# Modulation in rows with the query half first, and top-k selections in three rounds of 10, 11 and 11 bits

### Which function is being tuned?

```python
mod = (_silu(L0_c) @ L0_wmod).reshape(B, 6, 1, -1)
sa, ca, ga, sb, cb, gb = (mod[:, i] for i in range(6))
h = _layernorm(x) * (1 + ca) + sa
q, k, v = silu(h @ Wq), silu(h @ Wk), h @ Wv        # rope on q and k, 16 heads of 16
out = (tril * (q @ k.T)) @ v * sigmoid(h @ Wg1 @ Wg2)
x = x + ga * (layernorm(out) * ln_w + ln_b) @ Wo
h = _layernorm(x) * (1 + cb) + sb
acts = gelu(h @ input_patterns.T).mean(over the sequence)       # 2048, the top 256 are kept
p = gelu(kept(acts) @ process_input_weights.T)                  # 1024, the top 128, softmax
o = gelu(softmax(top p) @ process_values @ output_input_weights.T)   # 2048, the top 256
x = x + gb * (kept(o) @ output_patterns)
```

### Which lines change?

The first two of the six modulation parts are computed as rows (one column of `silu_c` is the stationary operand), copied, and turned back into columns. The products of tile 0 with the query weights run ahead of those with the key weights, and the low part of the value weights moves from VectorE to GpSimd. The numbers and places of idle products change. The selections take three rounds (5 upper bits each; 5, 6 and 6 lower bits), with 33 levels and up to 64 steps; the digits are copied to bf16 by GpSimd, and the comparison of the second and third round is a bf16 one on VectorE. The first selection's first 10 columns are prepared while the last input groups run. `wp_over` is asked for when 25 groups are done.

```diff
-WP_AHEAD = 4
-DIGIT = 4
-LEVELS = 1 << DIGIT
-ROUNDS = 32 // (2 * DIGIT)
+WP_AHEAD = 7
+LEVELS = 32
+LOWS = (32, 64, 64)
+SHIFTS = (22, 11, 0)
+TOPS = (27, 17, 6)
+ROUNDS = len(LOWS)
-IDLE_FIRST = 12
-IDLE_SECOND = 5
-IDLE_THIRD = 6
+IDLE_FIRST = 8
+IDLE_HALF = 1
+IDLE_ROWS = 2
+IDLE_COLUMNS = 4
+IDLE_SILU = 3
+IDLE_TURNED = 3
+IDLE_VALUES = 2
+        low_ge = place_over("low_ge", [P, ROUNDS, MOST, JIN], BF16)
+        low_lt = place_over("low_lt", [P, ROUNDS, MOST, JIN], BF16)
-        low_ge = place("low_ge", [P, 2, JIN, LEVELS], BF16)
-        low_lt = place("low_lt", [P, 2, JIN, LEVELS], BF16)
-            return ((0, LATE), (LATE, J)) if n == 0 else ((0, J // 4 + 3), (J // 4 + 3, J))
+            return ((0, EARLY), (EARLY, LATE), (LATE, J)) if n == 0 else ((0, J // 4 + 2), (J // 4 + 2, J))
...
+                        pool.tensor_tensor(w_lo[:, :, QK:WCOLS], w_raw[:, :, QK:WCOLS], w_hi[:, :, QK:WCOLS].bitcast(F32),
+                                           ALU.subtract).then_inc(wv_lo_ready, 1)
...
+            def first_qk():
+                pe.wait_ge(wq_hi_ready, 1)
+                pe.wait_ge(h_hi_ready, 1)
+                for part in range(2):
+                    cols = slice(part * E, (part + 1) * E)
+                    if part:
+                        pe.wait_ge(wk_wv_hi_ready, 1)
+                    for i, (h, w, k) in enumerate(terms):
+                        if part == 0 and i == 2:
+                            pe.wait_ge(h_lo_ready, 1)
+                        if i == 4:
+                            pe.wait_ge(w_ready, part + 1)
+                        last = mm(ps_qk[:, cols], h[:, 0, k, :], w[:, k, cols], i == 0, i == len(terms) - 1)
+                last.then_inc(qk_ps, 1)
...
-            run_idle(IDLE_SECOND)
-            pe.wait_ge(silu_c_ready, 1)
+            pe.wait_ge(silu_c_ready, 2)
+            pe.wait_ge(mod_zeroed, 1)
             for k in range(KT):
+                if k:
+                    run_idle(IDLE_HALF)
                 pe.wait_ge(wmod_in[k], 16)
                 for c in range(4):
-                    last = mm(ps_s[1][:, c:c + 1], wmod_sb[:, k, c * P:(c + 1) * P], silu_c[:, k, :], k == 0 and c == 0, k == KT - 1)
+                    last = mm(ps_s[0][32 * c:32 * c + B, 0:P], silu_c[:, k, :], wmod_sb[:, k, c * P:(c + 1) * P],
+                              k == 0, k == KT - 1)
             last.then_inc(mod_ps, 1)
-            run_idle(IDLE_THIRD)
+            run_idle(IDLE_ROWS)
+            pe.wait_ge(mod_rows_ready, 1)
+            pe.transpose(ps_s[1][:, 0:P], mod_first[:], ident).then_inc(modT_ps, 1)
+            run_idle(IDLE_COLUMNS)
...
                         for j in range(first, end):
-                            mm(count_bank(n)[:, 0:LEVELS], high[:, j, 0:P], low_ge[:, i % 2, j, :], j == 0, False)
+                            mm(count_bank(n)[:, 0:LOWS[i]], high[:, j, 0:P], low_ge[:, i, 0:LOWS[i], j], j == 0, False)
...
+            def compare_b(i, js, turned_over):
+                dve.wait_ge(bf16_ready, turned_over)
+                dve.tensor_tensor(low_ge[:, i, :, js], digits_b[:, i, js].unsqueeze(1).broadcast_to((P, MOST, js.stop - js.start)),
+                                  steps_b[:, :, js], ALU.is_ge).then_inc(dve_ge_ready, 1)
...
+                    for piece, columns in enumerate(pieces(n, J)):
...
+                        if piece:
+                            if i == 1 and r == 0:
+                                compare_b(1, slice(LATE, J), 3)
+                            if i == 1 and r == 2:
+                                compare_b(1, slice(*columns), 5)
+                        highs(n, slice(*columns), rest, below)
...
+                    if i == 1 and r == 0:
+                        compare_b(2, slice(LATE, J), 3)
+                    if i == 1 and r == 2:
+                        compare_b(2, slice(*pieces(n, J)[1]), 5)
+                    flags_of(n, K)
+                    if r and i == 1:
+                        compare_b(2, slice(0, J) if r == 1 else slice(*pieces(n, J)[0]), r + 3)
```

More of the change, by code:

```diff
@@ L247, in adaln_program @@
         levels = place("levels", [P, ROUNDS, LEVELS + 1])
-        nibbles = place("nibbles", [P, LEVELS])
-        units = place("units", [P, ROUNDS, LEVELS])
+        steps = place("steps", [P, MOST])
+        units = place("units", [P, ROUNDS, MOST])
         sums = place("sums", [P, JIN])
@@ L263, in adaln_program @@
         found = place("found", [P, 2])
-        nibble = place("nibble", [P, JIN], I32)
-        low_ge = place("low_ge", [P, 2, JIN, LEVELS], BF16)
-        low_lt = place("low_lt", [P, 2, JIN, LEVELS], BF16)
-        flags = place("flags", [P, LEVELS])
+        digits = place("digits", [P, ROUNDS, JIN], I32)
+        digits_b = place("digits_b", [P, ROUNDS, JIN], BF16)
+        flags = place("flags", [P, MOST])
         part = place("part", [P, E])
@@ L503, in count_bank, with split_of, highs_of, ges_of @@
         def count_bank(n):
-            return ps_f[n % 2] if n else ps_v
+            return ps_f[1 - n % ROUNDS % 2] if n else ps_v
         SEL = [(JIN, NIN, KIN), (JPROC, NPROC, KPROC), (JOUT, NOUT, KOUT)]
-        LATE = JIN - 2
+        EARLY, LATE = JIN - 6, JIN - 2
         def pieces(n, J):
-            return ((0, LATE), (LATE, J)) if n == 0 else ((0, J // 4 + 3), (J // 4 + 3, J))
[L515 to L523, removed]
+            return ((0, EARLY), (EARLY, LATE), (LATE, J)) if n == 0 else ((0, J // 4 + 2), (J // 4 + 2, J))
+        def split_of(J):
+            return J // 4 + 2
+        def highs_of(n, piece):
+            return 2 * n + piece + 2 if n else piece + 1
+        def ges_of(r, i, piece):
+            if r == 0:
+                return 3 * piece + i + 1
+            if r == 1:
+                return 10 + i
+            return ((13, 13), (14, 15), (17, 16))[i][piece]
+        def resid_of(r, i):
+            return ROUNDS * r + i + 3
         def below_of(n):
@@ L604, in x_power, with split_gate_input @@
                                    ALU.pow).then_inc(x_rstd_ready, 1)
+            def split_gate_input(t):
+                pool.wait_ge(g_raw_ready, t + 1)
+                wait(pool, gT_ps, t)
+                pool.tensor_copy(g_parts[:, 0:2 * HD].rearrange("p (i d) -> p i d", i=2),
+                                 g_raw[:].unsqueeze(1).broadcast_to((P, 2, HD))).then_inc(g_parts_ready, 1)
+                pool.wait_ge(g_parts_ready, 2 * t + 1)
+                pool.tensor_tensor(g_parts[:, 2 * HD:3 * HD], g_raw[:], g_parts[:, 0:HD].bitcast(F32),
+                                   ALU.subtract).then_inc(g_parts_ready, 1)
             x_power(0)
@@ L609, in _ @@
                 t = tiles(step, 3)
[L610 to L617, removed]
+                if t:
+                    split_gate_input(t)
                 t = tiles(step, 2)
@@ L669, in _, with digits_to_bf16 @@
                     pool.tensor_tensor(wo_lo[:], wo_raw[:], wo_hi[:].bitcast(F32), ALU.subtract).then_inc(wo_ready, 1)
+            pool.wait_ge(tail_set, 16 * TAIL_CONSTS + 1)
+            pool.tensor_copy(steps_b[:], steps[:].unsqueeze(2).broadcast_to((P, MOST, JIN))).then_inc(bf16_ready, 1)
+            def digits_to_bf16(js, cut):
+                pool.wait_ge(digit_ready, cut)
+                pool.tensor_copy(digits_b[:, 1:ROUNDS, js], digits[:, 1:ROUNDS, js]).then_inc(bf16_ready, 1)
+            for n, piece in enumerate(((EARLY, LATE), (LATE, JIN))):
+                digits_to_bf16(slice(*piece), 2 * ROUNDS + ROUNDS * n)
+            for r in (1, 2):
+                digits_to_bf16(slice(0, SEL[r][0]), 3 * ROUNDS + ROUNDS * (r - 1) + ROUNDS)
         @block.scalar
@@ L810, in _, with complement, complements @@
                     act.activation(pat_hi[:, :, cols], pat_raw[:, :, cols], ACT.Copy).then_inc(pat_hi_ready, 1)
[L813 to L820, removed]
-            for i in range(1, ROUNDS):
-                complement(0, i, 0)
+            def complement(i, js):
+                act.activation(low_lt[:, i, :, js], low_ge[:, i, :, js], ACT.Identity, scale=-1.0,
+                               bias=1.0).then_inc(act_lt_ready, 1)
+            for i in range(1, ROUNDS):
+                act.wait_ge(dve_ge_ready, 4 + i)
+                complement(i, slice(EARLY, LATE))
+            for i in range(1, ROUNDS):
+                act.wait_ge(dve_ge_ready, 7 + i)
+                complement(i, slice(LATE, JIN))
+            def complements(r):
+                J = SEL[r][0]
+                for i in range(1, ROUNDS):
+                    for piece in ((1, 0) if r == 2 and i == 2 else (0, 1)):
+                        act.wait_ge(dve_ge_ready, ges_of(r, i, piece))
+                        complement(i, slice(*pieces(ROUNDS * r + i, J)[piece]))
             act.wait_ge(proc_ps, 1)
@@ L847, in _ @@
                            ACT.Gelu).then_inc(vals_ready, 1)
[L848 to L851, removed]
+            complements(2)
         @block.tensor
@@ L1021, in _ @@
```

(124 more changed lines are left out.)

156 lines of the change are left out of this document (75 added, 81 removed).

### Where does the old version spend its time?

One profiled execution on the slowest core, in us unless ns is written; L12 is line 12 of the kernel. 1 busy time (PEld: TensorE's weight loads), 2 busy tenths in 40 slices (PEclk: granted clock), 3 DMA queues, 4 the chain that ended last, 5 costly groups with the idle time before them and its releaser, 6 DMA issues.

```text
span 174.5 us, 4564 instructions; the slowest of 8 cores (172.7 to 174.5 us)
## 1 busy us (share of the span) xinstructions
PE 163.3 (94%) x1726; PEld 117.9 (68%) x1726; DVE 108.2 (62%) x365; ACT 88.9 (51%) x253; POOL 41.7 (24%) x76
## 2 busy tenths in 40 slices
PE   6986999989999999999999999999989998999990
PEld 2544488868898989787888888888835434344560
DVE  4159797989899998984251507400267656647632
ACT  3047545867977979695736565445521003702100
POOL 5032101816372827434216410000000000000000
PEclk9999699999999999999999999999999999999999
DMA  5999943030403030221000000000599902894004
GB/s 124 227 301 324 375 123 120 6 120 4 120 4 120 4 124 14 112 73 51 0 0 0 0 4 2 0 0 0 133 257 352 336 14 76 283 337 150 6 4 120
DMA packets 10886, 19.29 MB, mean 111 GB/s; under 512 B 1216, under 2 KB 7920, under 8 KB 10480
## 3 DMA queue, kind: packets, MB, share of 16 engines
q1 hardware_dynamic: 10576, 18.92, 34.8%
q10 hardware_dynamic: 288, 0.07, 0.2%
HBM read 18.47 MB, written 0.52 MB: 109 GB/s over the span
## 4 chain that ended last, share of the span: by engine, by line
PE 73%; DMA 11%; DVE 9%; issue 2%; ACT 2%; POOL 1%; DVEq 0%; SPq 0%; ACTq 0%
PE ps_f L857 30%; DMA wp_over<-wp_t 11%; PE ps_o L857 10%; PE ps_s L857 8%; PE ps_v L857 7%; PE ps_qk L857 7%; PE ps_t L932 4%; PE ps_t L857 3%; PE ps_f L932 2%; DVE high L1651 2%; PE ps_v L1109 1%; DVE qk_rot L1418 1%; DVE rope_s L1561 1%; DVE ps_qk L1581 1%; DVE low_ge L1639 1%
## 5 line engine op out<-in xcount | busy, mean ns | idle before, releaser
L691 ACT ACTIVATE ps_f<-ps_f 128x512 f32<-128x512 f32 x31 | 18.1, 583 | 20.8 <-PE ps_f L857 20.8
L857 PE MATMUL ps_f<-h_hi,pat_hi 128*128 128x512 f32 x62 | 24.6, 397 | 0.0
L857 PE MATMUL ps_f<-h_hi,pat_lo 128*128 128x512 f32 x62 | 24.2, 391 | 0.0
L857 PE MATMUL ps_f<-h_lo,pat_hi 128*128 128x512 f32 x62 | 24.2, 390 | 0.0
L857 PE MATMUL ps_t<-filler,ones_b 128*128 128x512 bf16 (+1 forms) x66 | 17.9, 358 | 0.0
L596 POOL TENSOR_TENSOR rstd<-var_eps,nhalf 128x1 f32<-128x1 f32 x16 | 8.8, 551 | 26.8 <-DVE var_eps L1301 26.8
L857 PEld LDWEIGHTS ps_f<-h_hi,pat_lo 128*128 128x128 f32 x62 | 11.6, 188 | 2.5
L857 PEld LDWEIGHTS ps_f<-h_hi,pat_hi 128*128 128x128 f32 x62 | 11.6, 188 | 2.4
L857 PEld LDWEIGHTS ps_f<-h_lo,pat_hi 128*128 128x128 f32 x62 | 11.7, 188 | 2.2
L1376 DVE TENSOR_TENSOR blocks<-ps_s,later_sb 128x512 f32<-128x512 f32 x16 | 10.2, 681 | 0.5 <-PE ps_s L857 0.5
L713 ACT ACTIVATE hT<-ps_t,modT 128x128 f32<-128x128 f32 x16 | 6.5, 457 | 7.9 <-DVE modT L1347 6.6
(11 more groups left out here) (254 smaller groups left out, 389.9 us busy)
## 6 DMA issues: line engine op xcount, KB each, us to landing
wp_own<-wp_t SPq DMA_DIRECT2D x7, 512.0 KB, 3.9
wp_over<-wp_t SPq DMA_DIRECT2D x1, 2560.0 KB, 12.9
pat_raw<-pat_t SPq DMA_DIRECT2D x1, 2048.0 KB, 9.9
wp_over<-wp_t SPq DMA_DIRECT2D x1, 2048.0 KB, 19.2
outpat_sb<-outpat SPq DMA_DIRECT2D x1, 2048.0 KB, 16.6
wmod_sb<-wmod SPq DMA_DIRECT2D x1, 1024.0 KB, 9.7
wout_sb<-wout_t SPq DMA_DIRECT2D x1, 1024.0 KB, 10.0
wmod_sb<-wmod SPq DMA_DIRECT2D x2, 256.0 KB, 4.1
```

The costliest lines, as they stand in the source:

```text
L691: act.activation(group_bank(n)[:, :], group_bank(n)[:, :], ACT.Gelu, accum_out=acc[:, b, j, half:half + 1]).then_inc(gelu_done, 1)
L857: return pe.matmul(out_ap, lhsT, rhs, start=start, stop=stop, skip_group_check=True)
```

### How long did it take before?

| | |
|---|---|
| median of 3 runs (range) | 176.82 us (176.38 to 177.2) |
| the profiled execution | 176.31 us, its span 174.5 us |
| busy: PE, DVE, ACT, POOL | 163.3, 108.2, 88.9, 41.7 us |
| longest piece of the chain that ended last | 102.76 to 122 us: PE `ps_f`, 84 matmul records, 19.16 us (14 groups) |
| the transfer `wp_over`, second piece | 2048 KB, 19.2 us from issue to landing |
| the mask of the first, second, third selection starts | 137.37, 153.55, 167.48 us |
| granted clock of TensorE, 17 to 21 us | 0.61 (1.00 or near it elsewhere) |
| products with `wp_own`: 24 records, next group starts after | 1.29 us; an f32 product of 256 columns is two records |

### Faster or slower?

The kernel now needs 9.5% more time.

| | before | after |
|---|---|---|
| median | 177.01 us (4 runs) | 193.12 us (4 runs, 192.74 to 194.31) |
| ratio to before, 95% interval | | 1.095 (1.089 to 1.101) |
| profiled execution, its span | 176.31, 174.5 us | 193.14, 191.3 us |

What follows compares the result with a forecast made beforehand. Bounds: a chain through all engines first, a weight transfer between, selection rounds last. Gains of 2.5 + 0.6 + 1.3 + 0.5 + 0.2 = 5.1 us take 176.8 to 171.7 us, range 169.5 to 174.3 us.

Steps and rivals of the forecast that it cites:

- The counts, the failed step: Selection rounds, 1.93 us each: dropping one is partly paid back, 0.25 us a round for more levels, as much for comparisons.
- the strongest way to the other side: Rival: each of nine selection rounds costs 1.2 us more, GpSimd takes the early gain back; 178.5 us; chance of slower 0.05.
- the beginning: Kernel start, up to the first SiLU: SiLU 2 us earlier, about 0.5 us more from idle products holding the clock; 2.5 us.
- The transfer: Weights after the first selection: requested 4.1 us earlier, they land ahead of need; 48 products run on, 0.6 us less.
- The selections' own gains: Three selections at the end: one round dropped in each, net 1.3 us in the first, 0.5 second, 0.2 third.

### Why was the prediction wrong?

**The main cause of the 16 us is the memory order of the comparison results.** The change stores them so that a counting matmul reads its 32 or 64 columns 32 bytes apart. Each column then costs 1.84 ns: a count of 64 columns takes 118 ns, and 32 of them, one round on 2048 activations, 3.9 us. With the results side by side the same counts take 31 ns each at full clock. With memory order and order of work turned around, and everything else of the change kept, the kernel took 176.20 us and 0.992 of the time before (0.986 to 0.998), where the change as made takes 1.095. So about 10% of the time, 17 to 18 us, hangs on the two orders, and the rows say which part: the first selection fell from 14.05 to 7.88 us and the third from 15.89 to 9.93 us with the counts, although VectorE's comparisons of 640 results became slower (0.81 us and not 0.49). Turning only the memory order, with the engines still writing in the old order, gave 211.39 us: results written 128 bytes apart cost 4.7 ns each on VectorE, 3.0 us for 640, and ScalarE, which also read them at that distance, took 3.1 us. The Trainium skill, in Advanced Engine Details and Errata, section SBUF Cachelines, says that the memory has lines of 16 bytes and that a different line for every access brings a penalty. The runs agree: columns 16 bytes apart cost as much as 32 bytes apart (0.45 us for four counts in both), and those 2 bytes apart about a quarter (31 ns a count and not 118). Distances between 2 and 16 bytes were not run.

**The counts, the failed step.** The forecast took 1.3, 0.5 and 0.2 us off the three selections for the round that each drops. Its sum priced a round by VectorE's wider `high`, 0.25 us, and by the comparisons, as much again, and had no term for TensorE's counts, which were taken to stay as they were. In the first and third selection they cost 3.9 us a round and not the 1.0 us of before. The first selection became 4.8 us longer where 1.3 us less was forecast, the second 1.7 us longer where 0.5 less was, the third 6.3 us longer where 0.2 less was: 14.8 us against the forecast. Strided operands were named only as the strongest way to the other side, at 1.2 us for each of nine rounds. That comes to 10.8 us on 171.7, 182.5 us, and to 185.0 us with the beginning's 2.5 us taken back as well, so the 178.5 us given there doesn't follow from its own terms; it was too small in either form.

**The low clock, not foreseen.** While TensorE worked on such counts its granted clock fell to half, in the first and third selection, on all cores (means of 0.92 to 0.94). The counts themselves don't feel it: ten of them began 1.18 us after the ten before at 0.54 as at 1.00. What follows does: the last products and the addition to x came 4.56 us after the last mask and not 2.72, 1.8 us of the loss. With both orders turned the mean clock of the profiled execution was 0.99 to 1.00 and the 1.8 us were back. That slow reads bring the fall on is not shown: with the memory order alone turned the counts were fast and the clock was lower still (means of 0.86 to 0.89), while TensorE waited for the writes, 2.06 us ahead of one group of counts.

**The transfer, right in mechanism and size.** The forecast was that asking for the weights 4.1 us earlier takes their transfer off the path and gives 0.6 us, the products running on from the mask at 0.107 us each. In the kernel with the orders turned, the stretch from the mask to `part`, the copy of the product's result, took 6.12 us and not 6.69, and no product waited for the weights.

**The selections' own gains, right in two of three once the counts are fast.** There the first selection took 7.88 us and not 9.27 (1.4 us less; forecast 1.3), the second 7.47 and not 8.29 (0.8 less; forecast 0.5), the third 9.93 and not 9.64, 0.3 more where 0.2 less was forecast. Its three rounds took 2.9, 3.1 and 2.4 us where four had taken 2.3, 1.9, 1.9 and 1.9: the wider first round and the second, where VectorE compares 640 results between its two halves of `high`, take back all that the dropped round gives. From the last sums to the addition to x this core took 2.5 us less than the one of before (39.6 and 42.1 us); the ratio of 0.992 stands for 1.4 us, 0.4 to 2.5 by its interval.

**The beginning, wrong.** Forecast were 2.5 us less: 2 us from an earlier first SiLU, as the modulation comes in rows and the query products run ahead of the key products, and 0.5 from the clock. Alone on the kernel before, the beginning gave a ratio of 0.998 (0.990 to 1.006). The columns of the modulation came at 8.68 us and not 7.3, and the first SiLU started at 12.84 us and not 11.3. The products waited 0.61 us for the low part of the tokens on GpSimd, until 11.36 us, and from there TensorE went on without a wait to the end of the key half, which the SiLU needs as well: its one instruction reads 512 columns. Running the query half first could therefore not start it before the key half was done. The transfer of the next tiles of x then held VectorE for 1.10 us, until 16.99 us. On cores with full clock the last sums came 0.5 us earlier at best (126.25 against 126.71 us), and the slowest core was one whose clock fell to half, from about 22 to 29 us in the profiled execution of the kernel after. The idle products held the clock over 17 to 21 us, as forecast, at 1.00 on all eight cores; before, only two of the eight had been near 0.6 there. But on the slowest core it fell later and for longer, and why stays open: four more idle products in TensorE's idle stretch ahead of it gave no gain (0.990 beside 0.992 of the time before).

### What carries over to other kernels?

Price the operands of every matmul that a change touches by the distance between their elements and not by the number of columns alone: find the innermost step in bytes of the moving operand, the one whose columns a matmul reads one after another. When reader and writer want different orders, turn both or neither, since turning the tile alone moved the cost to the writers and made it worse. And give the parts of a change a measurement each: a good transfer and a shorter selection were hidden here behind one layout.

### What did the runs show of the hardware?

- A bf16 moving operand of TensorE with its columns 16 or 32 bytes apart costs 1.75 to 1.85 ns a column (0.45 us for four counts of 64 columns at either distance; 118 ns a count at 32 bytes, at a clock of 1.00 and of 0.54 alike). Side by side, a count of 64 columns takes 31 ns at full clock, hardly more than one of 16 before, about 25 ns, and 53 ns at half clock.
- VectorE wrote bf16 results 128 bytes apart at 4.7 ns each (3.00 us for 640), and ScalarE, reading and writing at that distance, took 4.8 ns each (3.08 us), against 0.8 and 1.2 ns when runs of 10 lie side by side (0.49 us, 0.74 us).
- TensorE's clock fell to half after a stretch in which the profile shows it as busy: from 171.3 to 175.4 us it was busy for 4.00 of 4.10 us with strided counts at clock 1.00, and from 175.4 to 180.4 us the clock was at 0.54. That the strided counts bring the fall on is not shown: it was gone with reads and writes both side by side, but not with the reads alone (means of 0.86 to 0.89), where TensorE waited for the writes.
